# Loads of x in the steady steps move from SyncE's DMA queue to ScalarE's

**Profile.** The page is one execution under the profiler, slowest core; times in us unless marked ns, Lnnn a source line. Parts: engine busy times, 40 slices in busy tenths (PEclk is TensorE's granted clock), DMA queues, the critical chain, the costliest instruction groups (busy, mean ns, idle before and its releaser), DMA issues.

```text
span 1394.5 us, 23303 instructions
## 1 busy us (share of the span) xinstructions
PE 1329.7 (95%) x7275; PEld 1140.1 (82%) x7275; DVE 1080.4 (77%) x2286; ACT 873.3 (63%) x1385; POOL 222.9 (16%) x140
## 2 busy tenths in 40 slices
PE   5559999999999999999999999999999999999999
PEld 4548888888788888888888888888888888888887
DVE  7686878788887887878788787888888788886642
ACT  6445565766656676575666756576665667666454
POOL 2110121211111221111112112121111122110000
PEclk9779999999999999999999999999999999999999
DMA  9124345454544445354454544545453545533223
GB/s 338 43 73 135 129 147 171 137 174 149 153 133 161 151 164 171 119 181 137 141 171 144 181 137 140 171 137 174 148 156 130 164 149 163 181 114 114 82 100 128
DMA packets 109759, 205.49 MB, mean 147 GB/s; under 512 B 10032, under 2 KB 11184, under 8 KB 109616
## 3 DMA queue, kind: packets, MB, share of 16 engines
q1 hardware_dynamic: 109616, 203.73, 44.9%
HBM read 103.03 MB, written 100.66 MB: 146 GB/s over the span
## 4 chain that ended last, share of the span: by engine, by line
PE 75%; DVE 15%; issue 6%; ACT 3%; DMA 0%; DVEq 0%; ACTq 0%
PE main L384 15%; PE main L386 15%; PE main L385 15%; PE bank_f L507 3%; ACT x_hi L647 3%; DVE pooled L860 3%; PE bank_c L384 2%; PE bank_c L386 2%; PE bank_c L385 2%; PE bank_d L384 2%; PE bank_d L385 2%; PE bank_f L434 2%; PE bank_d L386 2%; DVE x_lo L846 2%; DVE work L991 1%
## 5 line engine op out<-in xcount | busy, mean ns | idle before, releaser
L656 ACT ACTIVATE staged<-main,small 128x512 f32<-128x512 f32 x384 | 262.9, 688 | 364.0 <-PE main L386 351.1
L384 PE MATMUL main<-x_hi,m_hi 128*128 128x512 f32 x1152 | 470.7, 409 | 4.7 <-issue 4.7
L386 PE MATMUL main<-x_hi,m_lo 128*128 128x512 f32 x1152 | 450.8, 391 | 0.0
L385 PE MATMUL main<-x_lo,m_hi 128*128 128x512 f32 x1152 | 450.4, 391 | 0.0
L846 DVE SCALAR_TENSOR_TENSOR x_lo<-xs,small,x_hi 128x1536 fp32r<-128x1536 f32 x128 | 238.0, 1860 | 138.4 <-ACT x_hi L647 138.1
L373 POOL TENSOR_TENSOR pooled_sum<-pooled_sum,pooled 128x384 f32<-128x384 f32 x112 | 192.7, 1721 | 765.5 <-DVE pooled L876 765.5
L386 PEld LDWEIGHTS main<-x_hi,m_lo 128*128 128x128 f32 x1152 | 216.2, 188 | 47.6
L860 DVE TENSOR_REDUCE pooled<-xs 128x384 f32<-128x1536 f32 x128 | 223.4, 1745 | 40.0 <-DMA xs<-x 32.9
L384 PEld LDWEIGHTS main<-x_hi,m_hi 128*128 128x128 f32 x1152 | 217.1, 188 | 45.5 <-issue 7.1
L385 PEld LDWEIGHTS main<-x_lo,m_hi 128*128 128x128 f32 x1152 | 217.3, 189 | 38.1
L647 ACT ACTIVATE x_hi<-xs,small 128x1536 fp32r<-128x1536 f32 x128 | 201.3, 1573 | 0.0
(11 more groups left out here) (196 smaller groups left out, 2118.2 us busy)
## 6 DMA issues: line engine op xcount, KB each, us to landing
xs<-x SPq DMA_DIRECT2D x128, 768.0 KB, 5.5
y<-staged SPq DMA_DIRECT2D x384, 256.0 KB, 3.6
xs<-L_conv_qk_w SPq DMA_DIRECT2D x1, 1152.0 KB, 14.3
xs<-L_conv_v_w SPq DMA_DIRECT2D x1, 576.0 KB, 15.2
xs<-L_conv_proj_w SPq DMA_DIRECT2D x1, 576.0 KB, 10.9
small<-L_conv_temperature SPq DMA_DIRECT2D x4, 0.4 KB, 9.7
small<-L_conv_qk_b SPq DMA_DIRECT2D x2, 1.5 KB, 7.8
small<-L_conv_v_b SPq DMA_DIRECT2D x1, 1.5 KB, 5.8
```

What stands on the lines that cost most here:

```text
L384: nc.tensor.matmul(dst, lhs[0], rhs[0], start=start, stop=False, skip_group_check=skip)
L385: nc.tensor.matmul(dst, lhs[0], rhs[1], start=False, stop=False, skip_group_check=skip)
L386: return nc.tensor.matmul(dst, lhs[1], rhs[0], start=False, stop=stop, skip_group_check=skip)
L656: nc.scalar.activation(staged[:, u % STAGES, :], main_bank[u % 3][:, :], ACT.Identity, bias=bias[:, NT * s.parity + o:NT * s.parity + o + ...
```

**Timings so far.**

- time, median of 3: 1397.86 us (1394.36 to 1399.16)
- the profiled execution: 1396.28 us, its span 1394.5 us
- PE busy: 1329.7 us (95%)
- DVE busy: 1080.4 us (77%)
- ACT busy: 873.3 us (63%)
- DMA queue q1: 203.73 MB, 44.9% of 16 engines' span
- loads of x: 128, 768.0 KB each, 5.5 us from issue to landing
- stores of y: 384, 256.0 KB each, 3.6 us from issue to landing
- chain that ended last: PE 75%, DVE 15%, issue 6%, ACT 3%

**Task.**

```python
def conv1x1(x, w, b):
    return einsum('oc,bchw->bohw', w, x) + b

def layer(x):                                    # x here is _gn(x), normalised over 32 groups of channels
    v = conv1x1(x, v_w, v_b).reshape(B, nh, hd, H * W)
    x_ = x.reshape(B, C, H//2, 2, W//2, 2).mean(axis=(3, 5))
    q, k = split(conv1x1(x_, qk_w, qk_b))        # each B, nh, hd, (H/2)*(W/2)
    q, k = q / norm(q), k / norm(k)              # norms along the positions
    attn = softmax(einsum('bhdn,bhen->bhde', q, k) * temperature)
    out = einsum('bhde,bhen->bhdn', attn, v).reshape(B, C, H, W)
    return conv1x1(out, proj_w, proj_b)

return x + layer(_gn(x))
```

**Patch.** The function `load` moves out of SyncE's program and takes the queue as an argument. The loads of the prologue stay on SyncE. Those of the steps (`reload`, with the same wait on `lo_ready`) move into ScalarE's program, behind the evacuation of the first unit of each chunk; SyncE's steps then hold the stores alone.

```diff
--- before.py
+++ after.py
@@ -276,16 +276,16 @@
 
             return main_bank[2] if isinstance(s.b, int) and s.b < 2 else bank_f
 
+        def load(queue, s, j):
+            queue.dma_start(xs[:, slot(s, j), :].rearrange("p (t n) -> p t n", t=NT),
+                            xv[bass.ds(s.b, 1), :, :, j * CH:(j + 1) * CH].rearrange(
+                                "a p t n -> p (a t) n")).then_inc(x_loaded[slot(s, j)], 16)
+
         block = ctx.enter_context(nc.Block())
 
 
         @block.sync
         def _(sp):
-            def load(s, j):
-                sp.dma_start(xs[:, slot(s, j), :].rearrange("p (t n) -> p t n", t=NT),
-                             xv[bass.ds(s.b, 1), :, :, j * CH:(j + 1) * CH].rearrange(
-                                 "a p t n -> p (a t) n")).then_inc(x_loaded[slot(s, j)], 16)
-
             def store(s, j):
 
                 for o in range(NT):
@@ -294,25 +294,17 @@
                     sp.dma_start(ov[bass.ds(s.b, 1), :, o, j * CH:(j + 1) * CH].rearrange("a p n -> p (a n)"),
                                  staged[:, u % STAGES, :]).then_inc(out_stored[u % STAGES], 16)
 
-            def reload(s, j):
-
-                n = following(s, (j + 1) // NCH)
-                sp.wait_ge(lo_ready, NCH * s.b + j + 2)
-                load(following(n, 2), (j + 1) % NCH)
-
-            def step(s, reloads):
+            def step(s):
                 for j in range(NCH):
-                    if j < reloads:
-                        reload(s, j)
                     store(s, j)
 
             for j in range(NCH):
-                load(fixed(0), j)
+                load(sp, fixed(0), j)
             sp.dma_start(raw_qk, qk_w.rearrange("(k p) c -> p k c", p=P)).then_inc(raw_qk_loaded, 16)
             sp.dma_start(raw_v, v_w.rearrange("(k p) c -> p k c", p=P)).then_inc(raw_vp_loaded, 16)
             sp.dma_start(raw_p, proj_w.rearrange("(p t) d -> p t d", t=NT)).then_inc(raw_vp_loaded, 16)
             for j in range(NCH - 3):
-                load(fixed(1), j)
+                load(sp, fixed(1), j)
             with nc.allow_non_contiguous_dma(reason="a few hundred single words, once"):
                 for hh in range(4):
                     sp.dma_start(temp[HEAD * hh:HEAD * (hh + 1), :],
@@ -327,16 +319,13 @@
             sp.wait_ge(w_lo_ready, NT * NT + NT)
             sp.wait_ge(w_hi_ready, NT * NT + 2 * NT)
             for j in range(NCH - 3, NCH):
-                load(fixed(1), j)
-            sp.wait_ge(lo_ready, 1)
-            load(fixed(2), 0)
-            step(fixed(0), NCH)
+                load(sp, fixed(1), j)
+            step(fixed(0))
             with sp.Fori(0, (B - 4) // 2) as i:
                 for s in pair(i):
-                    step(s, NCH)
-            step(fixed(B - 3), NCH - 1)
-            step(fixed(B - 2), 0)
-            step(fixed(B - 1), 0)
+                    step(s)
+            for b in range(B - 3, B):
+                step(fixed(b))
             for u in range(STAGES):
                 sp.wait_ge(out_stored[u], 16 * B * UNITS // STAGES)
 
@@ -656,6 +645,12 @@
                 nc.scalar.activation(staged[:, u % STAGES, :], main_bank[u % 3][:, :], ACT.Identity,
                                      bias=bias[:, NT * s.parity + o:NT * s.parity + o + 1]).then_inc(evacuated, 1)
 
+            def reload(s, j):
+
+                n = following(s, (j + 1) // NCH)
+                act.wait_ge(lo_ready, NCH * s.b + j + 2)
+                load(act, following(n, 2), (j + 1) % NCH)
+
             def take_squares(s, j):
 
                 act.wait_ge(x_loaded[slot(s, j)], 16 * (s.half + 1))
@@ -784,7 +779,7 @@
                 if u in first.squares:
                     take_squares(fixed(1), first.squares[u])
 
-            def step(s, with_chain=True, with_intake=True):
+            def step(s, with_chain=True, with_intake=True, reloads=NCH):
                 for u in range(UNITS):
                     if with_intake:
                         intake(following(s, 2), u, steady)
@@ -792,6 +787,8 @@
                         chain(following(s, 1), u, steady)
                     evacuate(s, u)
                     j, o = divmod(u, NT)
+                    if o == 0 and j < reloads:
+                        reload(s, j)
                     if o == NT - 1:
                         if j + 2 < NCH:
                             split_hi(s, j + 2)
@@ -800,13 +797,15 @@
                     if with_intake and u in steady.squares:
                         take_squares(following(s, 2), steady.squares[u])
 
+            act.wait_ge(lo_ready, 1)
+            load(act, fixed(2), 0)
             step(fixed(0))
             with act.Fori(0, (B - 4) // 2) as i:
                 for s in pair(i):
                     step(s)
-            step(fixed(B - 3))
-            step(fixed(B - 2), with_intake=False)
-            step(fixed(B - 1), with_chain=False, with_intake=False)
+            step(fixed(B - 3), reloads=NCH - 1)
+            step(fixed(B - 2), with_intake=False, reloads=0)
+            step(fixed(B - 1), with_chain=False, with_intake=False, reloads=0)
 
 
         @block.vector
```

**Estimate beforehand.** Where the change acts, short relays between ScalarE and VectorE feed TensorE; the DMA queue is under half busy. 13 us at the seventh loads plus 1 to 2 us elsewhere: 1412 us predicted, slower by 1%, range 1398 to 1428.

**Outcome.** Change in run time: +2.0%.

The changed kernel takes 1424.67 us (median; 1422.46 to 1427.93) against 1397.49 us: a ratio of 1.0198, 95% interval 1.0177 to 1.0219. It is slower by 27 us.

What follows compares the result with a forecast made beforehand.

Steps and rivals of the forecast that it cites:

- Slower, through the seventh load of a step: Behind unit 18's evacuation, ScalarE waits for chunk 7's low part and issues the load, starting L723 2.8 us late; slower: 0.71.
- The size of that stall, 0.9 us x 14 = 13 us: VectorE's consumer starts 1.2 us late, 0.28 us is slack, so about 0.9 us stalls TensorE in each of fourteen steps.
- The delay of VectorE: VectorE's consumer, waiting for the first 0.48 us copy of L723, starts near 674.2 instead of 672.99 us: 1.2 us later.
- the slack: VectorE's series ends at 676.44 us and TensorE uses it from 676.72, so 0.28 us of the delay costs nothing.
- The loads come at the same time or some us later, which gains nothing: Loads moved to ScalarE come no earlier than before, some of them some us later; no gain counted, no cost named.
- Small delays elsewhere, 1 to 2 us: Small delays of ScalarE away from the seventh load add an estimated 1 to 2 us.
- For most chunks ScalarE pays only the issue: At loads other than the seventh, ScalarE spends about 0.57 us on the issue, mostly absorbed by its 206 us of idling.
- Stores off the loads' queue bring nothing: Stores no longer stand behind loads, but ScalarE waited for them only 10.5 us in 9 steps and has idle time beside.
- The counter-case of the forecast: A later wait takes up the 0.9 us; 1.2 us per step lost to late stores returns: about 1388 us; faster 0.12.

**Why the direction was right, and half of the loss missed.**

The main cause of the loss is that ScalarE, which runs in order, stops once per step at a wait and a DMA issue that cost SyncE nothing, in front of a copy that VectorE and then TensorE wait for. With the one load that does this moved alone, the kernel takes 1416.16 us, ratio 1.0129 (1.0100 to 1.0159), of the 1.0198 of the whole change; with that load alone put back it takes 1407.54 us. The forecast was 1412 us, slower by 14 us; the kernel lost 27. That the result still lies in the stated range of 1398 to 1428 us is in part luck: some 0.9% of the loss came by two paths that the forecast had priced at nothing and at 1 to 2 us.

- **Slower, through the seventh load of a step: right.** The forecast said that ScalarE would reach that load before the low part of chunk 7 was done, and start the high parts of the projected attention 2.8 us late. ScalarE idled 2.79 us there.
- **The size of that stall, 0.9 us x 14 = 13 us: too small.** The interval from unit 18 to unit 19 grew by 1.37 us, from 3.22 to 4.59, so 14 x 1.37 = 19 us. The delay of VectorE was forecast as 1.2 us; it was 1.36, as the load is issued 0.16 us after the low part ends. The term that failed is the slack: 0.28 us was subtracted, read at the last consumer of VectorE's series, the fold of the value weights. TensorE needs the series sooner, at the transposes that reuse `bank_f` once its first low part is read. These followed 0.12 us after that read in the kernel before, with no idle time of TensorE, and 0.10 us after it in the changed kernel, so the slack was some 0.02 us and nearly all of the delay reached TensorE.
- **"The loads come at the same time or some us later, which gains nothing": the step that failed outright.** It priced a later load at zero. The eighth load of a step, now issued 6.1 us ahead of the last evacuation instead of 7.6, is still in flight 2.5 us ahead of it, where the fetch of TensorE's instructions for the loop's next turn started in the kernel before. The fetch now starts 0.7 to 1.1 us ahead of the evacuation and ends later, and TensorE idles 1.64 to 2.06 us at the branch back to the loop's head, the back edge (0.22 to 0.70 before). This load moved alone costs a ratio of 1.0051 (1.0035 to 1.0068), 6.5 us. Issued 4.0 to 4.4 us ahead on SyncE, with nothing new on ScalarE, it costs 1.0074 (1.0050 to 1.0098): its time is the cause, not its queue. In what order the load and the fetch are served stays open. In the profiled run of the changed kernel the granted clock also fell to the 1.2 GHz level behind two of these idle times, for 3.4 us each.
- **Small delays elsewhere, 1 to 2 us: too small.** With the seventh and eighth loads both on SyncE and only the six others on ScalarE the kernel still takes 1404.79 us, ratio 1.0040 (1.0024 to 1.0056). VectorE's waits for loads nearly double there, from 20.3 to 39.6 us between 400 and 1200 us: the later issue again, by 1.5 us for chunk 4 of a step. That this is what costs the 0.4% is read from the trace and not isolated by a run. The term of 1 to 2 us had no row behind it.
- **"For most chunks ScalarE pays only the issue": wrong, but of little cost.** In the changed kernel ScalarE waits for the low part at other loads too, 10.2 us in 9 times before it copies transposed chunks and 8.3 us in 8 before the squares, between 400 and 1200 us. That such stops are absorbed, as the forecast said, fits the kernel with six loads on ScalarE: its intervals from unit 0 to unit 6 changed by -0.07 us in sum.
- **Stores off the loads' queue bring nothing: no gain is seen.** ScalarE's wait for stores, 10.5 us in 9 times, vanished, and stores landed in 2.3 us instead of 3.6, but TensorE did not wait for either. No run gave the stores a queue of their own and left the loads' time as it was.
- **The counter-case of the forecast, that a later wait of the step takes the stall up: it did not happen.** With the seventh load alone moved, the interval behind unit 18 grew by 1.41 us and the whole step by 1.39, on the mean of the loop.

The parts add up within their intervals: 1.29% + 0.51% + 0.40% = 2.2%, against 1.98% (1.77 to 2.19) measured together.

On the branch the Trainium skill (Runtime: NRT & Kernel Launch, Instruction fetch mechanics) says that a taken branch to a 16 KiB page outside the window forces a DMA fetch before execution goes on. The trace agrees: at all 40 back edges of eight kernels TensorE restarts 1.72 to 1.95 us after the end of a 16 KB fetch on queue 8.

**What to carry to other kernels.**

Before a DMA with a wait moves to a compute engine, look what that engine runs next and who waits for it: the wait and the issue both delay it, and the slack is that of the first consumer, buffer reuse included, not of the last. Price a later load as well: even where its data are not yet needed, it may stand in the way of another transfer, such as the instruction fetch of a loop.

**What was not expected of the hardware.**

- A load of 768 KB that is in flight near a loop's back edge makes TensorE's instruction fetch late. A shift of the load's issue by 1.5 us, from 7.6 to 6.1 us ahead of the last evacuation, moved the start of the fetch from 2.53 to 0.88 us ahead of that evacuation. TensorE restarted 1.72 to 1.95 us after the end of the fetch at all 40 back edges of eight kernels.
- The granted clock fell behind some of these idle times and not behind others as long: with the eighth load alone on ScalarE, for 3.4 us each behind 2.73, 1.84 and 2.48 us, and not behind 2.60 and 2.61 us (TensorE's idle times at the five back edges).
- A DMA issue of 0.55 us on ScalarE costs its full length where the engine had already become the last one waited for: 0.64 us of stall with the wait for the low part alone, 1.39 us with wait and load.
